# Layer norms with fewer steps and biases added on GpSimd, in a four-layer pipelined kernel

### What is the reference?

```
L0:  h = gelu(x @ Wi[e] + bi[e]);  r = h @ Wo[e] + bo[e] + x
     f = (r - mean) * rsqrt(var + 1e-12) * gamma[e] + beta[e]
L1:  f_new = relu(f + dt * stencil(f))          # differences along rows and columns
L2:  c = 0, 1: one hidden layer; c = 2: two hidden layers; otherwise 0
     r = mlp_c(x2) + b_c + x2;  x3 = layernorm(r, 1e-5) * gamma + beta
L3:  adapter: down, gelu, expert product, up;  r = up(...) + x3
     y = layernorm(r, 1e-5) * gamma + beta
```

### Which lines change?

The epsilon joins the statistics as a third group of three numbers (count 0, mean 0, and H times epsilon as its sum of squares), so that the aggregated variance already holds it. The reciprocal deviation is then one GpSimd pow. Layer 0 and the drained items of layer 3 get their affine part from two scalar_tensor_tensor operations per 256 columns; layer 2 is normalised by tensor_scalar on VectorE, at the place where x3 was scaled. Layer 3 in the steady steps keeps its form with one operation less. The three biases are added by tensor_tensor on GpSimd; the rows for it come with the gamma and beta of layer 0, or are loaded once.

```diff
 def inverse_deviation(k, at):
-    wait(pool, norm_act[k], ST * at.n)
-    nc.gpsimd.tensor_tensor(veps[k][:], mv[k][:, :, 1], eps_sb[k][:], ALU.add).then_inc(done, 1)
-    nc.gpsimd.tensor_tensor(mean_neg[k][:], mv[k][:, :, 0], minus_one[:], ALU.mult).then_inc(done, 1)
-    nc.gpsimd.tensor_tensor(rstd[k][:], veps[k][:], minus_half[:], ALU.pow).then_inc(done, 1)
-    nc.gpsimd.tensor_tensor(shift[k][:], mean_neg[k][:], rstd[k][:], ALU.mult)
+    nc.gpsimd.tensor_tensor(rstd[k][:], mv[k][:, :, 1], minus_half[:], ALU.pow).then_inc(rstd_step[k], 1)
 ...
 def add_row(target, row, signal):
-    nc.gpsimd.dma_start(target[:], row.partition_broadcast(P)..., accum_op=ALU.add).then_inc(signal, 16)
+    nc.gpsimd.tensor_tensor(target[:], target[:], row.to_broadcast([P, ST, H]), ALU.add).then_inc(signal, 1)
 ...
-def normalise(k, at):                     # on ScalarE, layers 0, 2, 3
-    act.wait_ge(rstd_step[k], RSTD_STEPS[k] * (at.n + 1))
-    for s in range(ST):
-        nc.scalar.activation(r[k][:, s], r[k][:, s], ACT.Identity, bias=shift[k][:, s:s + 1],
-                             scale=rstd[k][:, s:s + 1]).then_inc(norm_act[k], 1)
+def normalise3(at):                       # on ScalarE, layer 3 before the drain alone
 ...
-def affine(k, at, gamma, beta, result):   # on VectorE
-    nc.vector.tensor_tensor(result[:], r[k][:], gamma..., ALU.mult)
-    if beta is not None:
-        nc.vector.tensor_tensor(result[:], result[:], beta..., ALU.add)
+def scaled(source, k, s, gamma, result):
+    return nc.vector.scalar_tensor_tensor(result, source, mv[k][:, s, 0:1], gamma, ALU.subtract, ALU.mult)
+def shifted(k, s, beta, result):
+    return nc.vector.scalar_tensor_tensor(result, result, rstd[k][:, s:s + 1], beta, ALU.mult, ALU.add)
+def affine0(at):                          # scaled for each s; wait for rstd; shifted for each s
+def normalise2(at):
+    dve.wait_ge(rstd_step[2], at.n + 1)
+    for s in range(ST):
+        nc.vector.tensor_scalar(r[2][:, s], r[2][:, s], mv[2][:, s, 0:1], rstd[2][:, s:s + 1],
+                                ALU.subtract, ALU.mult).then_inc(ln_step[2], 1)
 ...
 # VectorE's step, after the stencil
-    affine(2, l3, rows_sb[:, G2_ROW], None, x3[l3.buf])
+    normalise2(l3)
+    scale2(l3)
 ...
 # TensorE
 def x3_transpose(at):
-    pe.wait_ge(norm_act[2], ST * (at.n + 1))
+    pe.wait_ge(ln_step[2], LN_STEPS[2] * at.n + LN_NORM)
```

More of the change, by code:

```diff
@@ L69 @@
 TP0, TP1, TM0, TM1, IDENT = range(5)
-LN_STEPS, LN_RESID, LN_STATS = {0: 7, 2: 6, 3: 2}, 1, {0: 5, 2: 5, 3: 1}
+LN_STEPS, LN_RESID, LN_STATS, LN_NORM = {0: 9, 2: 8, 3: 2}, 1, 5, 7
 PREP_STEPS, PREP_ROWS = 19, 15
 FINAL_STEPS, FINAL_READ = 2, 1
-RSTD_STEPS, MEAN3 = {0: 4, 2: 4, 3: 5}, 1
+RSTD_STEPS, MEAN3 = {0: 1, 2: 1, 3: 4}, 1
 SPLIT_STEPS = 1 + CHUNKS
-DRAIN_STEPS = 2 * ST
+DRAIN_STATS, DRAIN_STEPS = 2 * ST, 4 * ST
 DRAIN = B - 2
@@ L133, in program @@
         zero_sb = sb("zero_sb", [P, H])
-        minus_half, minus_one = sb("minus_half", [P, ST]), sb("minus_one", [P, ST])
-        per_h, minus_per_h = sb("per_h", [P, ST]), sb("minus_per_h", [P, ST])
-        eps_sb = {k: sb(f"eps{k}_sb", [P, ST]) for k in (0, 2, 3)}
+        minus_half, minus_per_h = sb("minus_half", [P, ST]), sb("minus_per_h", [P, ST])
         index_in = sb("index_in", [1, 3 * B], I32)
@@ L148, in program @@
         x_sb = [sb(f"x_sb{i}", [P, ST, H]) for i in two]
-        rows0_sb = [sb(f"rows0_sb{i}", [P, 2, H]) for i in two]
+        rows0_sb = [sb(f"rows0_sb{i}", [P, 3, H]) for i in two]
+        rows2_sb = sb("rows2_sb", [P, C2 + 1, H])
         b2b_sb = [sb(f"b2b_sb{i}", [P, 2]) for i in two]
@@ L156, in program @@
         r = {k: sb(f"r{k}", [P, ST, H]) for k in (0, 2, 3)}
-        stats = {k: sb(f"stats{k}", [P, ST, 6]) for k in (0, 2, 3)}
+        stats = {k: sb(f"stats{k}", [P, ST, 9]) for k in (0, 2, 3)}
         mv = {k: sb(f"mv{k}", [P, ST, 2]) for k in (0, 2, 3)}
@@ L160, in program @@
         summed = sb("summed", [P, 2, ST, H])
-        mean_neg = {k: sb(f"mean_neg{k}", [P, ST]) for k in (0, 2, 3)}
-        shift = {k: sb(f"norm_shift{k}", [P, ST]) for k in (0, 2, 3)}
-        veps = {k: sb(f"veps{k}", [P, ST]) for k in (0, 2, 3)}
+        mean_neg3, shift3n, veps3 = sb("mean_neg3", [P, ST]), sb("norm_shift3", [P, ST]), sb("veps3", [P, ST])
         rstd = {k: sb(f"rstd{k}", [P, ST]) for k in (0, 2, 3)}
@@ L205, in program @@
         w2_loaded, rows_loaded, w3_loaded = sem("w2_loaded"), sem("rows_loaded"), sem("w3_loaded")
+        rows2_loaded = sem("rows2_loaded")
         w2_raw_loaded, wi_loaded = sem("w2_raw_loaded"), sem("wi_loaded")
@@ L219, in program @@
         x3t_act, down_act, exp_act = sem("x3t_act"), sem("down_act"), sem("exp_act")
-        relu_act, hb_hi_act, norm_act = sem("relu_act"), sem("hb_hi_act"), {k: sem(f"norm{k}_act") for k in (0, 2, 3)}
+        relu_act, hb_hi_act, norm3_act = sem("relu_act"), sem("hb_hi_act"), sem("norm3_act")
         sum3_act, square3_act = sem("sum3_act"), sem("square3_act")
@@ L223, in program @@
         edges_act, edges_swapped = sem("edges_act"), sem("edges_swapped")
-        x_bias_added, x2_bias_added, y_beta_added = (
-            [sem(f"{n}{i}") for i in two] for n in ("x_bias_added", "x2_bias_added", "y_beta_added"))
+        x_bias_added, x2_bias_added, y_beta_added = sem("x_bias_added"), sem("x2_bias_added"), sem("y_beta_added")
         index_step, grid_step = sem("index_step"), sem("grid_step")
@@ L237, in program @@
         sp_passed, dve_passed, pool_passed = sem("sp_passed"), sem("dve_passed"), sem("pool_passed")
-        INDEX_STEPS, GRID_STEPS, FILLS = 10, 7, 8
+        INDEX_STEPS, GRID_STEPS, FILLS = 10, 7, 9
         def wait(eng, s, value):
@@ L308, in load_x @@
                 sp.dma_start(rows0_sb[at.buf][:],
-                             rows0[bass.ds(e, 1), 1:3].rearrange("o r h -> (o r) h").partition_broadcast(P)
+                             rows0[bass.ds(e, 1)].rearrange("o r h -> (o r) h").partition_broadcast(P)
                              ).then_inc(x_loaded[at.buf], 16)
@@ L341, in step @@
                 if at.on:
-                    if is_last(at):
+                    if is_drained(at):
                         for s in range(ST):
-                            sp.wait_ge(ln_step[3], LN_STEPS[3] * at.n + LN_RESID + 2 * (s + 1))
+                            sp.wait_ge(drain_step, DRAIN_STEPS * (at.n - DRAIN) + DRAIN_STATS + ST + s + 1)
                             sp.dma_start(out[at.n, s * P:(s + 1) * P], y[at.buf][:, s]).then_inc(y_stored[at.buf], 16)
                     else:
-                        sp.wait_ge(y_beta_added[at.buf], 16 * (at.use + 1))
+                        sp.wait_ge(y_beta_added, at.n + 1)
                         passed()
@@ L378, in _ @@
             pipeline(sp, step, 6, 3)
-            sp.wait_ge(y_stored[0], 16 * (B // 2 + 1))
+            sp.wait_ge(y_stored[0], 16 * (B // 2 + ST))
             sp.wait_ge(y_stored[1], 16 * (B // 2 + ST))
@@ L390, in _ @@
             for k, eps in ((0, EPS0), (2, EPS2), (3, EPS3)):
-                nc.gpsimd.memset(eps_sb[k][:], eps).then_inc(fills, 1)
+                nc.gpsimd.memset(stats[k][:, :, 6:8], 0.0).then_inc(fills, 1)
+                nc.gpsimd.memset(stats[k][:, :, 8:9], H * eps).then_inc(fills, 1)
             pool.wait_ge(fills, FILLS)
@@ L397, in inverse_deviation @@
                     return
[L398 to L402, removed]
-                wait(pool, norm_act[k], ST * at.n)
-                nc.gpsimd.tensor_tensor(veps[k][:], mv[k][:, :, 1], eps_sb[k][:], ALU.add).then_inc(done, 1)
-                nc.gpsimd.tensor_tensor(mean_neg[k][:], mv[k][:, :, 0], minus_one[:], ALU.mult).then_inc(done, 1)
-                pool.wait_ge(done, base + 1)
-                nc.gpsimd.tensor_tensor(rstd[k][:], veps[k][:], minus_half[:], ALU.pow).then_inc(done, 1)
-                pool.wait_ge(done, base + 3)
-                nc.gpsimd.tensor_tensor(shift[k][:], mean_neg[k][:], rstd[k][:], ALU.mult
-                                        ).then_inc(done, RSTD_STEPS[k] - 3)
+                wait(pool, ln_step[k], LN_STEPS[k] * at.n + LN_STATS)
+                nc.gpsimd.tensor_tensor(rstd[k][:], mv[k][:, :, 1], minus_half[:], ALU.pow).then_inc(rstd_step[k], 1)
             def mean3(at):
@@ L415, in mean3 @@
                 wait(pool, sum3_act, ST * (at.n + 1))
-                wait(pool, norm_act[3], ST * at.n)
-                nc.gpsimd.tensor_tensor(mean_neg[3][:], sum3[:], minus_per_h[:], ALU.mult).then_inc(rstd_step[3], 1)
+                wait(pool, norm3_act, ST * at.n)
+                nc.gpsimd.tensor_tensor(mean_neg3[:], sum3[:], minus_per_h[:], ALU.mult).then_inc(rstd_step[3], 1)
             def inverse_deviation3(at):
@@ L421, in inverse_deviation3 @@
                     return
+                done, base = rstd_step[3], RSTD_STEPS[3] * at.n
                 if is_drained(at):
-                    inverse_deviation(3, at)
```

(125 more changed lines are left out.)

6 lines of the change are left out of this document (removed).

### What does the profiler show before the change?

How to read it: one execution, slowest core, us unless ns; L and a number is a source line. 1 busy time by engine, 2 the same in 40 slices (tenths; PEclk the granted TensorE clock), 3 DMA queues, 4 the chain that set the end, 5 groups by cost and what they waited for, 6 DMA issues and landing times.

```text
span 466.4 us, 8880 instructions
## 1 busy us (share of the span) xinstructions
PE 395.6 (85%) x2278; PEld 353.3 (76%) x2279; DVE 327.4 (70%) x720; ACT 257.8 (55%) x617; POOL 187.9 (40%) x285
## 2 busy tenths in 40 slices
PE   6996849959999796979799996979899999959881
PEld 4885748849987786969699985969688998847661
DVE  1278897949487796958686784959695877667453
ACT  2434653627558382937566580938477575725452
POOL 0121161415145372725253372726263553736432
PEclk9799988979999898979899997989999999979996
DMA  7991977390554839383766748376656743423324
GB/s 215 317 370 30 332 195 249 34 266 20 115 204 63 270 65 277 58 262 72 157 168 93 229 56 266 71 176 149 164 171 108 236 52 69 58 30 63 41 53 96
DMA packets 43726, 69.01 MB, mean 148 GB/s; under 512 B 9266, under 2 KB 35890, under 8 KB 39602
## 3 DMA queue, kind: packets, MB, share of 16 engines
q1 hardware_dynamic: 30194, 55.46, 34.4%
q0 software_dynamic: 12784, 12.32, 23.0%
q10 hardware_dynamic: 720, 0.87, 0.5%
HBM read 64.41 MB, written 4.19 MB: 147 GB/s over the span
## 4 chain that ended last, share of the span: by engine, by line
PE 29%; DMA 17%; DVE 14%; POOL 13%; issue 12%; ACT 10%; POOLq 1%; SPq 1%; ACTq 1%; DVEq 0%
DMA x_sb<-in_rows 9%; PE h_ps L1004 7%; DMA p_plus<-edges 6%; PE o_ps L1032 6%; POOL rstd L407 4%; PE l2o_ps L1004 3%; ACT r L545 3%; DVE stats L777 3%; PE l2h_ps L1082 2%; PE l_ps L1139 2%; DVE r L771 2%; POOL norm_shift L409 2%; PE l2h_ps L1004 2%; POOL veps L404 2%; PE l_ps L1140 2%
## 5 line engine op out<-in xcount | busy, mean ns | idle before, releaser
L1032 PE MATMUL o_ps<-wo_sb,hT 128*128 128x256 f32 x512 | 115.6, 380 | 2.3 <-DVE f L800 2.3
L545 ACT ACTIVATE r<-r,norm_shift,rstd 128x256 f32<-128x256 f32 x96 | 52.4, 594 | 113.1 <-POOL norm_shift L409 110.2
L1032 PEld LDWEIGHTS o_ps<-wo_sb,hT 128*128 128x128 f32 x512 | 95.0, 190 | 14.5 <-issue 2.7
L404 POOL TENSOR_TENSOR veps<-mv,eps_sb 128x2 f32<-128x2 f32 x34 | 16.3, 479 | 210.0 <-DVE mv L784 208.9
L1004 PE MATMUL h_ps<-xT_hi,wi_lo 128*128 128x256 f32 x256 | 75.5, 295 | 7.9 <-DVE wi_lo L836 4.0
L1004 PE MATMUL h_ps<-xT_lo,wi_hi 128*128 128x256 f32 x256 | 74.4, 290 | 0.0
L1004 PE MATMUL h_ps<-xT_hi,wi_hi 128*128 128x256 f32 x256 | 74.2, 290 | 0.0
L576 ACT ACTIVATE hT<-h_ps,wo_sb 128x256 f32<-128x256 f32 x128 | 53.3, 471 | 32.1 <-PE h_ps L1004 26.9
L1004 PEld LDWEIGHTS h_ps<-xT_hi,wi_lo 128*128 128x128 f32 x256 | 51.4, 201 | 9.4 <-issue 7.4
L771 DVE TENSOR_TENSOR r<-o_ps,x_sb 128x512 f32<-128x512 f32 x16 | 11.1, 691 | 62.0 <-DMA x_sb<-in_rows 46.7
L1004 PEld LDWEIGHTS h_ps<-xT_lo,wi_hi 128*128 128x128 f32 x256 | 51.1, 200 | 0.1
(11 more groups left out here) (131 smaller groups left out, 963.6 us busy)
## 6 DMA issues: line engine op xcount, KB each, us to landing
wo_sb<-in_wo SPq DMA_DIRECT2D x15, 1028.0 KB, 9.0
wi_sb<-in_wi SPq DMA_DIRECT2D x15, 1024.0 KB, 7.3
xT_sb<-in_xT SPq DMA_DIRECT2D x16, 256.0 KB, 3.9
x_sb<-in_x SPq DMA_DIRECT2D x16, 256.0 KB, 3.8
rows_sb<-in_rows SPq DMA_DIRECT2D x16, 256.0 KB, 4.3
x_sb<-in_rows POOLq DMA_DIRECT2D x16, 256.0 KB, 6.2
x<-in_rows POOLq DMA_DIRECT2D x16, 256.0 KB, 5.9
y<-in_rows POOLq DMA_DIRECT2D x15, 256.0 KB, 5.8
```

The lines of the kernel that those rows point to most:

```text
L404: nc.gpsimd.tensor_tensor(veps[k][:], mv[k][:, :, 1], eps_sb[k][:], ALU.add).then_inc(done, 1)
L545: nc.scalar.activation(r[k][:, s], r[k][:, s], ACT.Identity, bias=shift[k][:, s:s + 1], scale=rstd[k][:, s:s + 1]).then_inc(norm_act[k], 1)
L1032: mm = nc.tensor.matmul(o_ps[:, s, :], hT[at.buf][:, it, s * P:(s + 1) * P], wo_sb[at.buf][:, it * H:(it + 1) * H], start=(it == 0), stop= ...
```

### How fast was the old version?

| | |
|---|---|
| median of 3 runs | 467.61 us |
| the profiled execution: span | 466.4 us |
| busy: PE / DVE / ACT / POOL | 395.6 / 327.4 / 257.8 / 187.9 us |
| chain that ended last: PE / DMA / DVE / POOL / issue / ACT | 29 / 17 / 14 / 13 / 12 / 10% |
| of it, DMA x_sb<-in_rows and DMA p_plus<-edges | 9% and 6% |
| PE busy in 60-410 us, per stretch of 60 us (last 50) | 47.7, 51.9, 53.7, 54.8, 54.5, 48.8 us |
| granted clock in the same stretches | 0.89, 0.96, 0.89, 0.94, 0.97, 1.00 |
| POOL veps, mean_neg, rstd, norm_shift (34 each), mean of one | 479, 413, 914, 484 ns |
| ACT normalising pass (96), mean of one | 594 ns |
| accumulating DMAs into x_sb, x2, y: issue to landing | 6.2, 5.9, 5.8 us |

### What was predicted before the run?

The prediction took a loop between VectorE, TensorE, ScalarE and GpSimd, not one full engine, to bound the steady steps. Plus 30 us over twelve steps, less 14 us, was given as plus 14 us: 480 us, range 450 to 500.

### What happened to the run time?

The edit cost 16.5% of the run time.

| | median | range | ratio to before, 95% interval |
|---|---|---|---|
| before | 467.76 us | 465.54 to 468.73 | |
| changed | 543.83 us | 543.55 to 545.54 | 1.1645 [1.1593, 1.1697] |

The change costs 76 us. First the page of the changed kernel (the profiled execution's span, the busy time, the slices, the queues, the chain).

What follows compares the result with a forecast made beforehand.

Steps and rivals of the forecast that it cites:

- The wait for the accumulating DMA on x vanishes: Steady step: VectorE's 4.99 us idle until the DMA puts the bias on x should vanish with a GpSimd add.
- The transpose closes a loop of VectorE, TensorE, ScalarE and VectorE: Steady step: layer-2 normalisation behind the stencil delays TensorE's transpose, projection and then hB_lo; 24.5 us around.
- The step of the sum: Steady step: the forecast length with GpSimd's holds and the lower clock included, 27.8 us against 25.3.
- one microsecond for the clock: Steady step: TensorE idles some 6 us before the transpose and returns at a lower clock, estimated 1 us a step.
- more where c = 2: Steady steps with a second hidden layer: the 24.5 us path becomes longer, no size given.
- The steady steps together: Twelve steps at 27.8 us against 25.3 were to add 30 us.
- GpSimd's adds hold VectorE, 2.3 us a step: Steady step: VectorE operations last until GpSimd's adds end; two such adds fall inside the loop, 2.3 us.
- In the drain [...] this is about 9 us; with the bias, 14 us: Drain: four chained layer norms shorten, saving about 9 us, and 14 us with the bias wait gone.
- The sum: Whole kernel: plus 30 us over twelve steady steps, less 14 us, written as plus 14 us.
- The other side, 444 us, if the adds fit into idle time and the clock holds: Whole kernel: adds fit VectorE's idle time, steps take 24.5 us; 467.6 - 10 - 14 = 444 us; chance of faster 0.30.

### Why the prediction missed its range, though it named the loop

The forecast was 480 us, slower, range 450 to 500. The kernel took 543.8 us against 467.8. The direction was right, the size was not: plus 12 us forecast, plus 76 us measured. Two terms failed: what the loop costs in a steady step, and the sign of the drain.

The main cause is the place of the layer-2 normalisation. It moved from ScalarE to VectorE, which runs it in program order after the whole stencil. TensorE needs it for a transpose ahead of the second half of the projection. TensorE's wait at that transpose went from 2.4 us in all to 106.7 us, and behind fifteen of the sixteen waits its granted clock was 0.50 to 0.63 (over 4.3 us from the transpose on), where it had been 1.00 in the kernel before. With the same two instructions moved ahead of the second half of the stencil, and nothing else changed, the kernel took 451.6 us. With them back on ScalarE it took 425.3 us.

Point by point (a step is counted from one hB_lo, the low half of the split hidden result of layer 2 on VectorE, to the next):

- *The wait for the accumulating DMA on x vanishes.* It did: 46.7 us of VectorE's idle time under that name before, none after. But it was replaced at the same residual by 46.1 us of waiting for the projection, so nothing of it was left in this kernel. With the normalisation back on ScalarE, the kernel took 425.3 us with GpSimd's adds and 446.6 us with accumulating DMAs; how much of these 21 us is this wait was not shown, as the chain that ended last in the slower one went through the transfer of the edge rows.
- *The transpose closes a loop of VectorE, TensorE, ScalarE and VectorE.* The loop was there, but longer than forecast. The step of the sum was "So 27.8 us against 25.3, over twelve steps". A step without a second hidden layer took 30.0 us from one hB_lo (289.85) to the next (319.88). The stretch on VectorE was 19.4 us rather than 18.8, the adds holding it for 2.7 us rather than 2.3; the transpose 1.1 rather than 0.5; the projection 5.3 rather than the 4.5 that 3.5 and one microsecond for the clock make; the rest of the loop 4.15 rather than 4.0, and the hand-over to TensorE 0.14 us. Half the clock on transpose and projection is the largest of these.
- *"more where c = 2"*, the items with a second hidden layer, was named and never put into the sum. In four of the sixteen items the first MLP product stands in the loop as well, and hB_lo follows the one before after 35.3 us (254.51 to 289.85).
- *The steady steps together* cost 67.4 us (thirteen steps of 31.24 us against 26.05, from residual to residual); the sum had 30. From hB_lo to hB_lo the nine steps without a second hidden layer went from 25.5 to 30.0 us on average, the four with one from 27.2 to 34.5. So of the missing 37 us some 25 come from the ordinary loss of 4.5 us a step, for which the sum had 2.5; some 12 from what the second hidden layer adds to it; and 2 to 3 from the thirteenth step. The first of these is the term that failed most.
- *GpSimd's adds hold VectorE, 2.3 us a step.* Held, and more: with the biases back on DMAs VectorE was busy 39.7 us less, 2.5 us per item, and the kernel 42.3 us faster. The third add, to x, was counted as outside the loop, but holds a small stencil operation inside it: the two of a step took 1.32 us together, 0.25 before.
- *"In the drain [...] this is about 9 us; with the bias, 14 us."* This term had the wrong sign. The drain from the last layer-0 residual took 65.0 us against 54.9. The savings as listed do not make 9 us either: 0.48, 0.41, 0.48 and twice 0.59 us, less 1 us on VectorE, are 1.5 us a norm and 6 us for four. The misplaced normalisation stands in the drain too: the first one there ends 21.1 us after the last layer-0 residual begins (476.63 to 497.69), where ScalarE had ended it after 13.1 us (411.49 to 424.61). Even with it back on ScalarE the drain took 52.2 us, 2.7 us less than before and not 14; what ends the waits there was not taken apart. The prediction had built the loop for the steady steps and then left it out of the drain.
- *The sum.* "plus 30 us, less 14 us" is plus 16, not plus 14. The slip is small beside the rest: 37 us in the steady steps and 24 us in the drain, against 2.3 us that the start gave back.
- *The other side, 444 us, if the adds fit into idle time and the clock holds.* Neither happened in this kernel: the adds held VectorE, and the clock behind the wait was 0.50. With the normalisation on ScalarE the clock was 1.00 in the 23 us of steady steps that were read, and the kernel took 425.3 us.

The upper edge of the range, 500 us, lay 16 us over the 484 us that the terms of the sum give. The steady steps alone came 37 us over their term.

### What carries over to other kernels?

When an operation moves to another engine, the question is not only what it costs there but behind what it now stands in that engine's order, and who is waiting for it. Write out the loop from that wait back to the same place, with every branch of the data in it and again for the drain. VectorE's busy time grew by 58 us and the time by 76 us, which looks like one cause and was not: with the same instruction moved within the order, and the busy time still 55 us above the kernel before, the time fell by 92 us.

### What did the runs show of the hardware?

- A VectorE operation with two SBUF inputs and a GpSimd add held each other. In the changed kernel one of 128x512 on VectorE grew from 0.68 to 1.76 us when a GpSimd add had begun to run, and the add from 1.29 to 1.72 us when VectorE had been first. VectorE operations of the same size with one input in PSUM kept their length beside an add: the first sum of the Euler step (l_ps plus w) 0.69 us, a layer-3 residual 0.69 us, and, with the normalisation back on ScalarE, the low half of the transposed x2 0.68 us in fourteen steps. The Trainium skill, page "SBUF — State Buffer", section "SBUF: two separate sides", has it as an exclusive lock on a port pair, held for the whole instruction. The trace agrees in both orders.
- What a hold cost depended on the chain. With the loop closed, GpSimd's adds made VectorE's busy time 39.7 us longer and the kernel 42.3 us slower. With the normalisation on ScalarE they made it 28.7 us longer (361.5 against 332.8 us) and the kernel 21 us faster. In that pair the accumulating DMAs brought 43.7 us of idle time at VectorE's layer-0 residual (32.3 us of it for the bias) and 29.7 us of waiting at TensorE for the edge rows, against 0.9 and 7.0 us with the adds, and the chain that ended last went through the edge rows (9% of the span). How the 21 us divide among these was not tested.
- The small transfer of the two edge rows landed in 3.2 us (median; at most 7.5) in the kernel before and in 1.7 us (at most 2.5) in the changed one. The accumulating DMAs alone do not explain it: with them put back it took 1.7 us (at most 4.4) while the normalisation stood on VectorE, and 4.0 us (at most 5.6) with it on ScalarE. What falls beside the transfer differs in these kernels; which part of it matters stays open. In the prediction nothing had been counted for this.
- An idle time of TensorE of 2.17 us left the projection after it at 3.69 us; idle times of 4.52 and 7.25 us were followed by 5.38 and 5.47 us for the same records.
